# Moving the mixing branch of a graph transformer layer from the node loop into the edge stream

**Profiler page.** One profiled execution on the slowest core, in us unless ns is written; L12 is line 12 of the kernel. 1 busy time (PEld: TensorE's weight loads), 2 busy tenths in 40 slices (PEclk: granted clock), 3 DMA queues, 4 the chain that ended last, 5 costly groups with the idle time before them and its releaser, 6 DMA issues. The chain is left out here.

```text
span 2885.5 us, 41185 instructions
## 1 busy us (share of the span) xinstructions
PE 1974.6 (68%) x8208; PEld 1382.7 (48%) x8209; DVE 1712.1 (59%) x3913; ACT 1407.0 (49%) x4790; POOL 1307.5 (45%) x1293
## 2 busy tenths in 40 slices
PE   4888866755246666665665666666757369999966
PEld 2555543432123333343343434343446369999954
DVE  6988798988135454544545445455678234444458
ACT  2544443332246747566565765747754124434434
POOL 2322200001735656656665565656217546666622
PEclk9999985556655656666666665657765579999987
DMA  4000000000423433333343333334153823333345
GB/s 151 21 19 19 19 6 0 0 0 10 122 85 102 112 96 108 109 106 106 102 112 99 103 110 105 108 98 112 36 176 42 115 68 106 107 101 106 104 134 165
DMA packets 133144, 245.18 MB, mean 85 GB/s; under 512 B 32277, under 2 KB 81347, under 8 KB 133009
## 3 DMA queue, kind: packets, MB, share of 16 engines
q0 software_dynamic: 54176, 140.57, 18.0%
q1 hardware_dynamic: 70190, 94.19, 11.1%
q10 hardware_dynamic: 8642, 9.08, 1.8%
HBM read 208.85 MB, written 34.88 MB: 84 GB/s over the span
## 5 line engine op out<-in xcount | busy, mean ns | idle before, releaser
L1019 POOL DMA_INDIRECT big<-feat_d,pair_idx x832 | 798.9, 960 | 552.3 <-PE wide L1144 294.1
L1144 PE MATMUL wide<-big 128*128 128x260 f32 x1664 | 757.0, 591 | 171.0 <-ACT big L1046 105.6
L1046 ACT ACTIVATE big<-big 128x64 f32<-128x64 f32 x3328 | 803.9, 336 | 16.1 <-issue 14.7
L1391 DVE TENSOR_TENSOR big<-big,wide 128x260 f32 x832 | 352.9, 424 | 580.4 <-PE wide L1144 340.0
L1144 PEld LDWEIGHTS wide<-big 128*128 128x128 f32 x1664 | 389.1, 275 | 298.9 <-ACT big L1046 186.3
L1108 PEld LDWEIGHTS wide<-score_parts,hot_t 128*128 128x128 bf16 x832 | 107.2, 129 | 347.0 <-issue 308.8
L1108 PE MATMUL wide<-score_parts,hot_t 128*128 x832 | 110.5, 188 | 199.8 <-DVE hot_t L1304 88.4
L1038 ACT ACTIVATE wide<-wide 128x4 f32<-128x4 f32 x26 | 4.1, 158 | 475.1 <-PE wide L1135 458.5
L2007 PEld LDWEIGHTS p_h<-xT,w_sb 128*128 128x128 f32 x1808 | 221.2, 193 | 8.0 <-issue 2.3
L2007 PE MATMUL p_h<-xT,w_sb 128*128 128x128 f32 x1808 | 221.7, 276 | 2.0 <-issue 2.0
L311 ACT ACTIVATE big<-big 128x896 f32<-128x896 f32 (+2 forms) x153 | 137.7, 900 | 169.9 <-DVE big L595 152.5
(11 more groups left out here) (347 smaller groups left out, 3184.7 us busy)
## 6 DMA issues: line engine op xcount, KB each, us to landing
big<-code_d SPq DMA_DIRECT2D x52, 512.0 KB
big<-in_L_ffn_w_dram SPq DMA_DIRECT2D x32, 512.0 KB
b_sb<-in_L_ffn_b_dram SPq DMA_DIRECT2D x113, 128.0 KB
big<-feat_d,pair_idx POOLq DMA_INDIRECT x832
big<-moe_d SPq DMA_DIRECT2D x7, 1792.0 KB, 9.9
feat_d<-feat_sb SPq DMA_DIRECT2D x49, 130.0 KB, 2.1
y_d<-Y ACTq DMA_DIRECT2D x7, 896.0 KB
X<-in_x_dram SPq DMA_DIRECT2D x6, 1024.0 KB, 11.9
```

The lines of the kernel that those rows point to most:

```text
L1019: nc.gpsimd.indirect_dma_start(out=rows[:, n // SB % RB, n % SB, :], out_offset=None, in_=m["feat_d"], in_offset=bass.IndirectOffsetOnAxis ...
L1046: ins = nc.scalar.activation(rows[:, b, s, cols], rows[:, b, s, cols], ACT.Copy, scale=rows[:, b, s, HF + h:HF + h + 1])
L1144: nc.tensor.matmul(sums[s % RING][:, 0:HF + H], onehot[:, s // GP % 2, s % GP, :], rows[:, b, s, :], start=True, stop=True).then_inc(summe ...
L1391: nc.vector.tensor_tensor(of, of, sums[s % RING][:, 0:HF + H], ALU.add).then_inc(added, 1)
```

**Timings so far.**

- median of 3 runs: 2571.6 us
- the profiled execution, span from first to last instruction: 2885.5 us
- PE, DVE, ACT, POOL busy: 68%, 59%, 49%, 45%
- node loop: about 36 to 387 us
- rest of the sort, with the end of the mixing branch: 387 to 694 us
- preparation of the stream: 694 to 830 us
- 26 blocks of the edge stream: 830 to 2109 us
- finish, routing, experts, combine: 2109 to 2885 us

**Reference program.**

```python
xn = _layernorm(x)
x = x + gnn(xn, W, a_self, a_neigh, bias, edge_weight, src, dst) + mix(xn[None], w_qkv, w_out, b_out)[0]
x = x + ffn(_layernorm(x))            # 16 experts, top 2, 256 -> 512 -> 256

def gnn(x, ...):                       # 4 heads of 64
    feats = einsum('nf,hfo->hno', x, W)
    e = leaky(s_self[:, src] + s_neigh[:, dst]) * edge_weight
    alpha = softmax of e over the edges of one src
    out = segment_sum(alpha * feats[dst], src) + bias;  return relu(out)

def mix(x, w_qkv, w_out, b_out):       # 8 heads of 64
    q, k, v = split(x @ w_qkv)
    k, v = inst_norm(k), inst_norm(v)  # over the 64 of a head, eps 1e-5
    dots = einsum('bhnd,bhne->bhde', k, v)
    out = einsum('bhnd,bhde->bhne', q, dots) / n
    return out @ w_out + b_out
```

**Patch.** The mixing branch is cut in three. In the node loop only the products k, v are formed, copied whole out of PSUM by ACT (`keep_kv`) and written by SP to memory (`kv_d`), with the turned tile (`xnT_d`). POOL adds the output bias to X in place (`shift`) and SP writes X to `xb_d`; Wq, turned, goes to `wqT_d`. X's place in SBUF is then free and holds buffers of the branch during the stream. In the edge stream blocks 0 to 12 each load the k, v of four tiles (one in the last), ACT squares them, DVE sums and normalises (three steps of Newton in place of ACT's root) and PE adds the dots at slots 8, 10, 12, 14 of the next block. Blocks 13 to 15 form G. Blocks 16 to 25 each take five turned tiles times G (PE at slots 8, 11, 14) and DVE adds them to X, which has been loaded again.

In the sort, `SLOT` goes to 6.5 units and a turn to 4.0, so that 82 swaps and 11 turns lie in the loop, 69 swaps and 9 turns behind it. A turn now transposes all keys into `p_turn` and all weights into the PSUM bank of that tile's k, v at the head of the tile, where before it went in four pieces between the tile's products. The stream's loops are cut: all engines run `blocks`, with blocks 0, 1 written out, 4 turns, blocks 10 to 15 written out, 3 turns, blocks 22 to 25 written out. PE's wait for `arg` moves ahead of the product with `drop`, since `p_arg` now lies where `p_row` does.

```diff
-    EARLY, SLOT, STATS, cost = 7.0, 4.0, 4.0, {"swap": 3.0, "sign": 0.5, "turn": 1.6}
+    EARLY, SLOT, STATS, cost = 7.0, 6.5, 4.0, {"swap": 3.0, "sign": 0.5, "turn": 4.0}
@@ node loop, SP @@
+                sp.wait_ge(t_copied, i + 1)
+                sp.dma_start(m["xnT_d"][...], xnT_s[:, i % 2, :, :]...).then_inc(t_stored[i % 2], 16)
                 sp.wait_ge(f_staged, i + 1)
                 sp.dma_start(m["feat_d"][i * P:(i + 1) * P, :], feat_sb[:, i % 2, :]).then_inc(f_stored[i % 2], 16)
+                sp.wait_ge(kv_staged, i + 1)
+                sp.dma_start(m["kv_d"][...], kv_sb[:, i % KVB, :]).then_inc(kv_stored[i % KVB], 16)
@@ node loop, ACT @@
-                nc.scalar.activation(k_sb[:, i % KB3, :], p_k[par], ACT.Copy).then_inc(k_copied, 1)
-                nc.scalar.activation(squares[:, par, 0:INNER], p_k[par], ACT.Square).then_inc(squared, 1)
-                nc.scalar.activation(squares[:, par, INNER:], p_v[par], ACT.Square).then_inc(squared, 1)
+                nc.scalar.activation(kv_sb[:, i % KVB, :], p_kv[i % 2][:], ACT.Copy).then_inc(kv_staged, 1)
@@ node loop, PE @@
+                if i >= 2:
+                    pe.wait_ge(kv_staged, i - 1)
                 for entry in turns:
-                    piece(entry, 0)
+                    keys_over(entry)
+                    weights_over(entry, p_kv[par])
...
+                    pe.wait_ge(w_back, entry[-1]["turn"] + 1)
@@ stream, the blocks @@
+        written(0, 1, "dots")
+        loop(1, DOTS // RB - 1, "dots", links + 13)
+        written(DOTS // RB - 1, DOTS // RB, "dots")
+        written(DOTS // RB, MIX // RB, "between")
+        loop(MIX // RB, LATE // RB - 1, "mix", links)
+        written(LATE // RB - 1, TURNS, "mix")
@@ stream, SP, at the end of block k @@
+                if stage == "dots" and not (isinstance(k, int) and k == 0):
+                    sp.wait_ge(dots_done, k)
+                    kv_batch(k + 1, 1 - b)
+                elif stage == "mix" and there(k + 1):
+                    sp.wait_ge(mix_psum, (k - MIX + 1) * 3)
...
@@ stream, PE @@
+                wait_apart(pe, arg_made, k + 1, crossed)
                 nc.tensor.matmul(p_arg[:, HS:HS + H], onehot[0:1, 0, 0, :], drop[:], start=True, stop=True)
-                wait_apart(pe, arg_made, k + 1, crossed)
+            def dots(k, b, i):
+                if i == 0:
+                    pe.wait_ge(v_scaled, k + 1)
+                for g in range(GRP):
+                    ins = nc.tensor.matmul(p_mix[:, g * P:(g + 1) * P], kv[:, b, i, INNER + g * P:INNER + (g + 1) * P],
+                                           kv[:, b, i, g * P:(g + 1) * P], ...)
+            def mix(k, c):
+                at, n = groups(k)[c]
+                pe.wait_ge(mix_added, (k - MIX) * 3 + (c + 1))
...
+                for i in range(at, at + n):
+                    for b in range(KB):
+                        ins = nc.tensor.matmul(p_mix[:, (i - at) * D:(i - at + 1) * D], turned_tile(k, i)[...], G[:, b, :], ...)
+                ins.then_inc(mix_psum, 1)
@@ stream, ACT, between slots 5 and 6 @@
+                nc.scalar.activation(squares[:, 0:n, :], kv[:, b, 0:n, :], ACT.Square).then_inc(squared, 1)
@@ stream, DVE @@
+            def sum_squares(k):
+                dve.wait_ge(squared, k + 1)
+                nc.vector.tensor_reduce(var[...], squares[:, 0:n, :]..., AX, ALU.add).then_inc(var_made, 1)
+            def scale_v(k, b):
+                chain(nc.vector.tensor_scalar(x, x, 1.0 / 64, EPS, ALU.mult, ALU.add))
+                chain(nc.vector.tensor_scalar(w.bitcast(I32), x.bitcast(I32), 1, None, ALU.logical_shift_right))
+                chain(nc.vector.tensor_scalar(y.bitcast(I32), w.bitcast(I32), -1.0, float(0x5f3759df), ALU.mult, ALU.add))
+                for _ in range(3):
+                    chain(nc.vector.scalar_tensor_tensor(out=w, in0=y, scalar=-0.5, in1=x, op0=ALU.mult, op1=ALU.mult))
+                    chain(nc.vector.tensor_tensor(w, w, y, ALU.mult))
+                    chain(nc.vector.scalar_tensor_tensor(out=y, in0=w, scalar=1.5, in1=y, op0=ALU.add, op1=ALU.mult))
+                chain(nc.vector.tensor_tensor(rkv[:, 0:n, :], both[:, :, 0, :], both[:, :, 1, :], ALU.mult))
+                nc.vector.tensor_tensor(v, v, rkv[:, 0:n, :].unsqueeze(3).to_broadcast([P, n, MH, 64]), ALU.mult).then_inc(v_scaled, 1)
+            def add_mix(k, c):
...
+                dve.wait_ge(mix_psum, (k - MIX) * 3 + (c + 1))
+                nc.vector.tensor_tensor(of, of, p_mix[:, 0:n * D], ALU.add).then_inc(mix_added, 1)
```

More of the change, by code:

```diff
@@ L212, in nodes_and_sort @@
     rest = plan[at:]
-    rest_swaps = [step for step, entry in enumerate(rest) if entry[0] == "swap"]
-    assert rest[0][0] == "turn" and KB * D <= 512
-    LATER = 6
-    share = len(rest) - LATER
-    tiles_at = [range(0)] * LATER + [range(-(-k * NT // share), -(-(k + 1) * NT // share)) for k in range(share)]
     def tiles_of(g):
@@ L930, in flat, with blocks, loop, written @@
         return t.rearrange("p h s -> p (h s)")
-    def blocks(eng, step):
-        with eng.Fori(0, TURNS - 1) as turn:
-            for b in range(RB):
-                step(RB * turn + b, b, turn)
-        for b in range(RB):
-            step(RB * (TURNS - 1) + b, b, TURNS - 1)
+    def blocks(eng, step, tally=None, links=0):
+        def loop(lo, hi, stage, per):
+            with eng.Fori(lo, hi) as turn:
+                if tally:
+                    tally.enter(turn, RB * per, lo)
+                for b in range(RB):
+                    step(RB * turn + b, b, turn, stage)
+                if tally:
+                    tally.leave(hi - lo)
+        def written(lo, hi, stage):
+            for k in range(RB * lo, RB * hi):
+                step(k, k % RB, k // RB, stage)
+        written(0, 1, "dots")
[4 more added lines that the diff above has]
+        written(LATE // RB - 1, TURNS, "mix")
+    def batch(k):
+        return range(DB if k < DOTS - 1 else 1) if isinstance(k, int) else range(DB)
+    def groups(k):
+        tiles = MB if not isinstance(k, int) or k < NSB - 1 else NT - MB * (NSB - 1 - MIX)
+        return [(c, min(2, tiles - c)) for c in range(0, tiles, 2)]
+    def turned_tile(k, i):
+        if not isinstance(k, int) or k < LATE:
+            return xt_early[:, i, :]
+        return xt_late[i // 4][:, i % 4, :]
     def there(k):
@@ L992, in step @@
                     spread_out(2 * k + 6)
-            with sp.Fori(0, TURNS - 2) as turn:
-                for b in range(RB):
-                    step(RB * turn + b, b, turn)
-            for k in range(RB * (TURNS - 2), NSB):
-                step(k, k % RB, k // RB)
+                mix_tables(k, b, stage)
+            blocks(sp, step)
         @block.gpsimd
@@ new lines, in heads_out, with fold @@
+            def heads_out(part):
+                if part == 0:
+                    pe.wait_ge(mix_w_in, 32)
+                    pe.wait_ge(dots_copied, 3)
+                else:
+                    pe.wait_ge(t_copied, part)
+                for c in range(2):
+                    g = 2 * part + c
+                    ins = nc.tensor.matmul(p_mix[:, c * D:(c + 1) * D], dots_sb[:, g, :], wout[:, g, :], start=True, stop=True)
+                ins.then_inc(t_done, 1)
+            def fold():
+                pe.wait_ge(t_copied, 2)
+                for b in range(KB):
+                    for g in range(GRP):
+                        ins = nc.tensor.matmul(p_mix[:, b * D:(b + 1) * D], wqT[:, g, b * P:(b + 1) * P], t_sb[:, g, :],
+                                               start=(g == 0), stop=(g == GRP - 1))
+                ins.then_inc(g_done, 1)
@@ new lines, in mixing @@
+            def mixing(k, b, stage, s):
+                if stage == "dots" and not (isinstance(k, int) and k == 0) or isinstance(k, int) and DOTS - 1 <= k <= DOTS:
+                    i = (s - 8) // 2
+                    if s % 2 == 0 and i in batch(k - 1):
+                        dots(k - 1, 1 - b, i)
+                elif stage == "mix":
+                    if s in (8, 11, 14) and (s - 8) // 3 < len(groups(k)):
+                        mix(k, (s - 8) // 3)
+                elif k == DOTS + 1 and s in (8, 14):
+                    heads_out((s - 8) // 6)
+                elif k == MIX - 1 and s == 8:
+                    fold()
@@ L1150, in step @@
+            def step(k, b, turn, stage):
                 more, later = there(k + 1), there(k + 2)
@@ L1394, in step, with adds @@
+            def step(k, b, turn, stage):
                 tile = tiles_of(mybir.EngineType.DVE, k * (SB // PACK), SB // PACK)
                 more, later = there(k + 1), there(k + 2)
+                def adds(slots):
+                    for s in slots:
+                        mixing(k, b, stage, s)
+                        add(k, tile, (s,))
                 if more:
```

525 lines of the change are left out of this document (244 added, 281 removed).

**Effect.** Run time went down by 0.7%.

The changed kernel takes 2552.1 us (median of four runs, 2548.3 to 2553.2), the kernel before, on the same chip, 2570.2 (2568.6 to 2573.3): a ratio of 0.993, 95% interval 0.9916 to 0.9944, or 18 us less. The forecast was 2551. The total is right; several of the terms that make it up are not, and they cancel. That it came out within 1 us is luck. This part shows which terms.

What follows compares the result with a forecast made beforehand. DVE's own instructions bound node loop and sort; in the edge stream no engine is full. -136 + 73 + 35 + 5 + 12 - 8 = -19 us from 2571.6 gave 2552, say 2551; range 2485 to 2630.

Steps and rivals of the forecast that it cites:

- The sum's own time: Whole kernel: gains carried over as microseconds, not a ratio; the profile's extra 314 us put probably in the edge stream.
- the cover: Blocks 0 to 12: DVE's waits and stand-stills swallow 4.2 of its 10.1 us a block, leaving 5.9 new.
- Part 1: Node loop and rest of the sort: DVE work -124, waits -35, turns +23, together -136 us.
- the turn: Sort turns in the node loop: 3.3 us DVE wait each, 36 for 11 against some 13 before, so +23 us.
- Part 2: Stream blocks 0 to 12, k, v products: 5.9 us new a block, PE and ACT 0, in all +73 us.
- Part 3: Stream blocks 16 to 25, x times G: +3.5 us a block, +35 in all; blocks 13 to 15 +5.
- Part 4: Stream, small terms: PE's wait for `arg` before drop +12 us, fewer loop turns -8, SP's new loads 0.
- A: Edge stream gives no cover, DVE's 10.1 us a block falls on the chain whole: 2625 us, chance 0.26.
- B: Edge stream bound by something else, such as POOL's 40 us a block, which hides DVE's work: 2497 us, chance 0.21.
- C: Node loop loses gain to a new wait on PE or ACT, its saving only -90: 2598 us, chance 0.11.
- D: Stream blocks written outside a loop are quick, 34 instead of 48 us, -112 more: 2440 us, chance 0.04.
- The blocks' lengths: Signs: blocks 1 to 11 of 54 to 58 us (60 no cover, 52 or less hidden), 16 to 23 of 52 to 56.

Runs made afterwards that it cites:

- the new profile: The kernel before, unchanged, profiled again: spans 2579.1 us, where the profile on record spans 2885.5.
- the kernel with part 2 alone: The changed kernel without x times G in blocks 16 to 25 (no x loads, products or additions): 2514.9 us, 45 below the changed kernel.

**Why the prediction came out, point by point.**

The mechanism was right: work leaves a stretch where DVE is full and falls in part on the stream. The size was right by luck: part 1 gave 16 us more than forecast, and the stream took 129 where the terms for it add up to 117 (73 + 5 + 35 + 12 - 8).

**The sum's own time.** To carry microseconds rather than a ratio was right, since the sort ends at the same microsecond in both profiles. What failed is that the earlier trace rows came from the stream of an execution 314 us too long, with PE at a lower clock, and that the cover for part 2 and the pace of the written pair were drawn from just these rows.

**Part 1, -136 forecast, -152 measured.** The waits: DVE's time not busy up to the sort's end fell from 658.8 - 569.1 = 89.7 to 506.9 - 462.6 = 44.3 us, 45 less, where -35 + 23 = -12 was forecast. The step that failed is the turn. Its waits in the loop are 18.3 - 5.7 + 7.6 = 20.2 us for 11 turns, 1.8 each and not 3.3, and the 6 turns before cost 21, not 13: +23 should have been -1. The work: DVE is busy 106.5 us less, not 124. The 133 us of the earlier trace rows went, but some 20 came back, as the swaps got slower beside POOL (below). My "0" for everything that isn't DVE's left that out. The two errors, +24 and -18 or so, with ten more microseconds of small waits gone than counted, give the 16.

**Part 2, +73 forecast, +94 measured** (+95 against the kernel without mixing). DVE's durations were right to 0.1 us. The step that failed is the cover: 4.2 of 10.1 us a block swallowed. Its first addend, 2.0 us of "waits for PE", was misread: the earlier trace rows names issue and DVE's own addition as the releasers there, and a lump fills one such gap only. Its second, half of the sum's 4.4, rested on stand-stills that are none in the new profile. What covers is POOL's 1.1 us a block and some slots caught up: 48.3 - 40.6 = 7.7 a block is new. PE's and ACT's zero holds to within 0.4 us a block under POOL's pace (40.7 with them and without DVE's part).

**Part 3, +35 forecast, +37.6 measured.** Right in sum, and in its mechanism: PE waits 28.8 us in nine blocks for the one bank, and DVE stands 2.38 us at slot 12 and 1.49 at slot 15. But measured against the kernel with part 2 alone it is 1165.4 - 1119.3 = 46, since POOL's lead is used up as well. Blocks 13 to 15, +5 forecast, -2.

**Part 4.** +12 for the order at drop: 0 in the kernel before, shown apart; in the changed kernel's slower blocks it was not tried. -8 for the loops: -3 with the order at drop in the kernel without mixing, where POOL sets the pace; where less is covered a turn is worth 4.5, more than the forecast had. SP's loads cost nothing: ACT waits in the stream for PE's arguments alone, and SP's wait for the products is 8.7 us in all.

**The rivals.** A (no cover) and B (bound by POOL) each had hold of one half. POOL is what a block of the kernel before waits for, as B says, but the rest would need only 1.1 us less; and DVE's work falls on the chain nearly whole, as A says. A's 2625 needed 9 and 7 us a block on top of a part 1 too small by 16. C's new wait did not come; what came was the slower swap, 19 of C's 46 us. D's written blocks are quick, by a sixth of what it gave.

**Two small slips.** The transfers out of the loop carry 768 KB a tile, not 640: X's 128 KB were left out. And 0.07 with a tenth of A and C gives 0.11 within 0.2% and 0.33 slower, not 0.09 and 0.35. Neither changes the forecast.

**The blocks' lengths** that I gave as signs (54 to 58, 52 to 56) were wrong, because they stood on the 48 to 50 of the old profile: they came out as 48.3 and 44.1. By these signs 48.3 would have meant B, while DVE's work fell on the chain almost as A says. The sign to use would have been the difference to an undisturbed block.

**What to carry to other kernels.**

Work moved off a full engine into a stretch where it waits in small pieces has to be cut to the size of those waits: thirteen steps of 0.2 us, 3.4 us in one lump, made a block 2.6 us shorter once they stood one by one in the gaps of 0.26 us between DVE's additions. A single buffer between two engines wants its next use further away than the two ever stand apart (three slots of 32 cost 35 us more than seven). With both, and the loops written out, the same idea gives 2435.6 us instead of 2560.3, which is 5.5% under the kernel before. And before waits are read off a profile, its span has to be held against the timed runs; here they differed by 314 us, and in the stream the waits and PE's durations (601 instead of 511 ns) were off, while the durations on DVE and POOL held.

**What the runs showed of the hardware.**

POOL's new addition of two SBUF tensors (L283) and DVE's differences of two SBUF tensors slow each other down. DVE's L525 takes 0.62 us when nothing runs on POOL (and L283 0.72 beside nothing on DVE), and together:

```profile
121.01 0.95 POOL L283 TENSOR_TENSOR X<-X,bout 128x256 f32<-128x256 f32 x1
121.31 1.14 DVE L525 TENSOR_TENSOR big<-big 128x448 f32<-128x448 f32 x1
```

Over the whole the group means are, in the loop of the kernel before (L582, L280) and of the changed one (L525, L278):

```profile
L280 POOL TENSOR_SCALAR xn<-X,mean,rstd 128x256 f32<-128x256 f32 x49 | 68.6, 1400 | 34.4 <-DVE rstd L495 34.3
...
L582 DVE TENSOR_TENSOR big<-big 128x448 f32<-128x448 f32 x47 | 29.4, 625 | 0.0
```

```profile
L278 POOL TENSOR_SCALAR xn<-X,mean,rstd 128x256 f32<-128x256 f32 x49 | 97.7, 1994 | 188.3 <-PE p_t L616 154.3 <-DVE rstd L451 34.0
...
L525 DVE TENSOR_TENSOR big<-big 128x448 f32<-128x448 f32 x54 | 40.2, 744 | 0.0
```

The Trainium skill ("SBUF — State Buffer", section "Who interferes with whom") says that a DVE instruction with two SBUF inputs contends with a GpSimd instruction that reads SBUF, since its second input comes through a read interface that the two share. The trace agrees: both engines lose, DVE 0.5 us where it meets L283. The swap of four lines costs 3.26 us in the loop (176.1 us of L538, L525, L523 and L524 for 54 of full width) against 3.03 before (142.6 for 47); over 82 swaps that is 19 us. Counted by instruction, against those of the same line and width that meet nothing on POOL, 13.6 of 18.6 us lie in differences that overlap L283, 2.9 in differences that overlap L278, 1.5 in copies that overlap both; in the loop of the kernel before, which has no L283, the same count gives 2 us in all. A run without L283 was not made.
